# Rearranged step orders of four engines in a two-layer transformer kernel

## The edit

Only the strings change; every engine does the same steps as before, each once a batch. On all four engines the place where a turn begins moves: `S.2`, `S.3`, `Podd.0`, `Podd.1`, `Peven.1` and `O.0` stand now at the end of the turn of their own batch, and `f_xdT` and `f_F` at the end of the turn before (one prime fewer). Beside that, steps change places with their neighbours: on TensorE `V.0` goes behind `f_Wo`, `Podd.0` ahead of `Q.4`, `S.0` ahead of `t_x3T`; on VectorE `f_norm.0` and `f_quant.0` go ahead of `qrt.3` and `max.3`, and `f_quant.1` ahead of `rsums.1`, `qrt.4`, `max.4` and `max.5`; on GpSimd `qrope.3` goes ahead of `norm.1`, and `f_xd` ahead of `qrope.4`. In the tail the `z_` steps are woven anew into the eighth batch's, among them `z_down.9` and `z_down.10` ahead of `t_up.4` on TensorE, and each `z_out` closer behind its `z_rstd` on GpSimd. The lists of ScalarE are rearranged to match and left out below.

```diff
--- before.py
+++ after.py
...
 PE_ORDER = """
-    S.2' Podd.0' w.0' w.1' Q.5' Peven.1' O.0' S.3' Podd.1' f_xdT.0'' Q.6' f_F.0'' Peven.2' w.2' Q.7' w.3' S.4'
-    Podd.2' w.4' t_x2T.0'' w.5' O.1' Peven.3' X.0 S.5' Podd.3' w.6' w.7' t_QK.0'' Peven.4' O.2' t_V.0'' S.6' Podd.4'
-    O.3' w.8' t_SL.1'' t_SL.0'' O.4' Peven.5' t_Gp.0'' S.7' t_SG.0'' Podd.5' K.0 t_PL.0'' O.5' t_OL.0'' Peven.6' K.1
-    t_oLT.0'' Podd.6' t_Y3.0'' Peven.7' Q.0 O.6' Podd.7' Q.1 t_x3T.0'' S.0 O.7' t_LG.0'' w.9' V.0 Q.2 f_Wo.0'
-    f_Wo.1' S.1 t_pos.0'' Q.3 Peven.0 Q.4
+    w.0' Peven.2' S.4' Podd.2' Q.7' t_x2T.0'' O.1' w.1' X.0 Peven.3' w.2' S.5' Podd.3' t_QK.0'' O.2' w.3' w.4'
+    w.5' Peven.4' t_V.0'' S.6' Podd.4' w.6' O.3' t_SL.1'' t_SL.0'' O.4' Peven.5' t_Gp.0'' S.7' Podd.5' t_SG.0''
+    K.0 t_PL.0'' O.5' t_OL.0'' Peven.6' K.1 t_oLT.0'' w.7' w.8' w.9' Podd.6' t_Y3.0'' Peven.7' Q.0 O.6' Podd.7'
+    Q.1 S.0 t_x3T.0'' O.7' t_LG.0'' Q.2 f_Wo.0' f_Wo.1' V.0 S.1 Q.3 Peven.0 Podd.0 Q.4 t_pos.0'' S.2 Q.5 Peven.1
+    O.0 S.3 Podd.1 f_xdT.0' Q.6 f_F.0'
 """
 PE_TAIL = """
...
-    z_down.3' z_hT.5' z_down.4' t_x3T.0' z_hT.6' z_up.8' z_down.5' z_T.10' z_hT.7' t_LG.0' z_down.6' z_hT.8' z_up.9'
-    t_1hot.0' z_up.10' t_up.0' z_down.7' t_up.1' t_down.0' t_up.2' z_hT.9' t_down.1' z_down.8' z_hT.10' t_up.3'
-    t_down.2' z_down.9' t_up.4' t_down.3' t_up.5' z_down.10' t_down.4' t_up.6' t_down.5' t_up.7' t_down.6' t_down.7'
-    t_moe.0'
...
+    t_oLT.0' z_up.6' t_Y3.0' z_hT.5' z_T.8' z_up.7' z_down.4' z_e.9' z_T.9' t_x3T.0' z_up.8' t_LG.0' z_hT.6'
+    z_e.10' z_down.5' z_T.10' z_hT.7' t_1hot.0' z_up.9' t_up.0' z_down.6' z_up.10' z_hT.8' z_down.7' t_up.1'
+    t_down.0' t_up.2' t_down.1' z_hT.9' z_down.8' z_hT.10' t_up.3' t_down.2' z_down.9' z_down.10' t_up.4'
+    t_down.3' t_up.5' t_down.4' t_up.6' t_down.5' t_up.7' t_down.6' t_down.7' t_moe.0'
 """
...
 DVE_ORDER = """
-    max.8' max.9' qrt.7' rsums.4' xTlo.0 max.10' max.11' w.0' t_means.0'' t_kL.0'' rsums.5' w.1' t_vL.0'' max.12'
-    max.13' t_sL.1'' t_sL.0'' t_G.0'' rsums.6' t_sG.0'' max.14' max.15' krt.0 t_softG.0'' t_oL.0'' rsums.7' krt.1
-    w.2' w.3' w.4' t_stats.2'' qrt.0 t_norm.2'' qrt.1 w.5' max.0 max.1 t_route.0'' w.6' w.7' qrt.2 rsums.0
-    t_route.1'' w.8' w.9' f_stats.0' max.2 max.3 qrt.3 f_norm.0' f_quant.0' rsums.1 qrt.4 max.4 max.5 f_quant.1'
-    f_quant.2' rsums.2 qrt.5 max.6 max.7 qrt.6 f_stats.1' rsums.3 t_slot.0'' f_norm.1'
+    rsums.3' max.8' max.9' qrt.7' rsums.4' max.10' xTlo.0 max.11' w.0' t_means.0'' t_kL.0'' rsums.5' t_vL.0''
+    max.12' max.13' t_sL.1'' t_sL.0'' w.1' t_G.0'' t_sG.0'' t_softG.0'' w.2' rsums.6' max.14' max.15' krt.0 w.3'
+    t_oL.0'' rsums.7' krt.1 w.4' t_stats.2'' qrt.0 t_norm.2'' w.5' w.6' qrt.1 max.0 max.1 t_route.0'' w.7' w.8'
+    t_route.1'' rsums.0 qrt.2 f_stats.0' w.9' max.2 f_norm.0' f_quant.0' qrt.3 max.3 f_quant.1' rsums.1 qrt.4
+    max.4 max.5 f_quant.2' qrt.5 rsums.2 max.6 max.7 qrt.6 f_stats.1' t_slot.0'' f_norm.1'
 """
...
 POOL_ORDER = """
-    qrope.7' norm.6' brows.0'' f_norm.1'' w.0' f_res.0' norm.7' krope.0 t_stats.2'' qrope.0 qrope.1 norm.0 qrope.2
-    f_stats.0' f_norm.0' f_z.0' norm.1 qrope.3 qrope.4 f_xd.0' norm.2 qrope.5 f_stats.1' norm.3 norm.4 qrope.6
-    t_scatter.0'' norm.5
+    w.0' f_res.0' norm.7' krope.0 t_stats.2'' qrope.0 qrope.1 norm.0 qrope.2 f_stats.0' f_norm.0' f_z.0' qrope.3
+    norm.1 f_xd.0' qrope.4 norm.2 qrope.5 f_stats.1' norm.3 norm.4 qrope.6 t_scatter.0'' qrope.7 norm.5 brows.0''
+    norm.6 f_norm.1'
 """
 POOL_TAIL = """
-    f_norm.1'' qrope.7' norm.6' t_stats.2'' norm.7' t_scatter.0'' f_res.0' f_stats.0' f_norm.0' f_z.0' f_xd.0'
-    f_stats.1' f_norm.1' z_rstd.0' z_rstd.1' z_out.0' z_out.1' z_rstd.2' t_stats.2' z_rstd.3' z_out.2' z_out.3'
-    z_rstd.4' z_out.4' z_rstd.5' z_rstd.6' z_out.5' z_rstd.7' z_out.6' z_rstd.8' z_out.7' z_out.8' z_rstd.9'
-    z_rstd.10' z_out.9' z_out.10' t_stats.3'
+    t_stats.2'' norm.7' t_scatter.0'' f_res.0' f_stats.0' f_norm.0' f_z.0' f_xd.0' f_stats.1' z_rstd.0' z_out.0'
+    z_rstd.1' f_norm.1' z_out.1' z_rstd.2' t_stats.2' z_out.2' z_rstd.3' z_out.3' z_rstd.4' z_rstd.5' z_out.4'
+    z_rstd.6' z_out.5' z_rstd.7' z_out.6' z_rstd.8' z_out.7' z_rstd.9' z_out.8' z_rstd.10' z_out.9' z_out.10'
+    t_stats.3'
 """
...
```

More of the change, by code:

```diff
@@ L120 @@
+    w.5' Peven.4' t_V.0'' S.6' Podd.4' w.6' O.3' t_SL.1'' t_SL.0'' O.4' Peven.5' t_Gp.0'' S.7' Podd.5' t_SG.0''
+    K.0 t_PL.0'' O.5' t_OL.0'' Peven.6' K.1 t_oLT.0'' w.7' w.8' w.9' Podd.6' t_Y3.0'' Peven.7' Q.0 O.6' Podd.7'
+    Q.1 S.0 t_x3T.0'' O.7' t_LG.0'' Q.2 f_Wo.0' f_Wo.1' V.0 S.1 Q.3 Peven.0 Podd.0 Q.4 t_pos.0'' S.2 Q.5 Peven.1
+    O.0 S.3 Podd.1 f_xdT.0' Q.6 f_F.0'
 """
 PE_TAIL = """
-    S.2' Podd.0' Q.5' O.0' Peven.1' S.3' Podd.1' f_xdT.0'' Q.6' f_F.0'' Peven.2' S.4' Q.7' t_x2T.0'' Podd.2'
@@ L123 @@
[L123 to L127, removed]
@@ L128 @@
-    z_T.6' t_PL.0' z_down.2' t_OL.0' z_T.7' z_hT.4' t_oLT.0' z_e.9' z_up.6' z_T.8' t_Y3.0' z_e.10' z_up.7' z_T.9'
-    z_down.3' z_hT.5' z_down.4' t_x3T.0' z_hT.6' z_up.8' z_down.5' z_T.10' z_hT.7' t_LG.0' z_down.6' z_hT.8' z_up.9'
-    t_1hot.0' z_up.10' t_up.0' z_down.7' t_up.1' t_down.0' t_up.2' z_hT.9' t_down.1' z_down.8' z_hT.10' t_up.3'
-    t_down.2' z_down.9' t_up.4' t_down.3' t_up.5' z_down.10' t_down.4' t_up.6' t_down.5' t_up.7' t_down.6' t_down.7'
-    t_moe.0'
+    Q.7' Peven.2' S.4' Podd.2' t_x2T.0'' O.1' t_QK.0'' O.2' Peven.3' t_V.0'' S.5' t_SL.1'' Podd.3' t_SL.0''
@@ new lines @@
+    Peven.4' t_Gp.0'' S.6' t_SG.0'' Podd.4' t_PL.0'' O.3' t_OL.0'' Peven.5' t_oLT.0'' S.7' Podd.5' t_Y3.0''
+    Peven.6' O.4' O.5' t_x3T.0'' Podd.6' t_LG.0'' O.6' Peven.7' t_pos.0'' Podd.7' O.7' f_Wo.0' f_Wo.1' z_e.0'
+    z_e.1' z_e.2' z_e.3' z_T.0' z_e.4' z_T.1' z_e.5' z_up.0' z_T.2' f_xdT.0' f_F.0' z_up.1' z_e.6' z_T.3' z_hT.0'
+    z_up.2' z_T.4' t_x2T.0' z_hT.1' z_T.5' t_QK.0' z_down.0' t_V.0' z_e.7' z_hT.2' z_up.3' t_SL.1' z_up.4' z_hT.3'
+    t_SL.0' z_e.8' t_Gp.0' z_down.1' z_down.2' t_SG.0' z_T.6' z_hT.4' t_PL.0' z_up.5' z_T.7' t_OL.0' z_down.3'
@@ L133 @@
+    t_oLT.0' z_up.6' t_Y3.0' z_hT.5' z_T.8' z_up.7' z_down.4' z_e.9' z_T.9' t_x3T.0' z_up.8' t_LG.0' z_hT.6'
+    z_e.10' z_down.5' z_T.10' z_hT.7' t_1hot.0' z_up.9' t_up.0' z_down.6' z_up.10' z_hT.8' z_down.7' t_up.1'
+    t_down.0' t_up.2' t_down.1' z_hT.9' z_down.8' z_hT.10' t_up.3' t_down.2' z_down.9' z_down.10' t_up.4'
+    t_down.3' t_up.5' t_down.4' t_up.6' t_down.5' t_up.7' t_down.6' t_down.7' t_moe.0'
 """
 ACT_ORDER = """
-    PTodd.0' exp.4' exp.5' w.0' oT.0' w.1' PTeven.1' PTodd.1' f_xdTsb.0'' exp.6' exp.7' PTeven.2' w.2'
@@ L136 @@
[L136 to L139, removed]
+    w.0' PTodd.2' exp.8' exp.9' t_x2Tsb.0'' PTeven.3' w.1' oT.1' xT.0 w.2' PTodd.3' t_qL.0'' w.3' exp.10' exp.11'
@@ L140 @@
+    oT.2' PTeven.4' w.10' w.4' w.5' w.11' PTodd.4' oT.3' exp.12' exp.13' w.6' PTeven.5' t_expL.1'' oT.4'
+    t_expL.0'' t_expG.0'' w.12' PTodd.5' t_pLT.0'' t_pLT1.0'' exp.14' exp.15' PTeven.6' t_oLTsb.0'' w.7' t_oGT.0''
+    oT.5' PTodd.6' w.8' w.13' PTeven.7' kd.0 oT.6' PTodd.7' t_x3Tsb.0'' w.9' oT.7' exp.0 exp.1 t_lexp.0'' Vsb.0
+    exp.2 PTeven.0 exp.3 PTodd.0 exp.4 exp.5 PTeven.1 f_xdTsb.0' PTodd.1 exp.6 exp.7 PTeven.2 oT.0
 """
 ACT_TAIL = """
-    PTodd.0' exp.4' exp.5' PTeven.1' PTodd.1' f_xdTsb.0'' exp.6' exp.7' PTeven.2' oT.0' t_x2Tsb.0'' PTodd.2'
@@ L143 @@
[L143 to L147, removed]
@@ L148 @@
-    z_relu.5' z_relu.6' z_hi.8' z_hTs.4' z_hTs.5' z_hi.9' z_hTs.6' z_relu.7' t_x3Tsb.0' t_x3hi.0' z_relu.8' z_hi.10'
-    z_hTs.7' t_lexp.0' t_1hotsb.0' z_relu.9' z_relu.10' z_hTs.8' t_hid.0' t_hid.1' t_hid.2' z_hTs.9' z_hTs.10'
-    t_hid.3' t_hid.4' t_hid.5' t_hid.6' t_hid.7' t_moeT.0'
+    t_x2Tsb.0'' PTodd.2' oT.1' t_qL.0'' exp.8' exp.9' oT.2' PTeven.3' exp.10' PTodd.3' exp.11' PTeven.4'
+    t_expL.1'' t_expL.0'' PTodd.4' t_expG.0'' t_pLT.0'' t_pLT1.0'' exp.12' exp.13' PTeven.5' oT.3' t_oLTsb.0''
@@ new lines @@
+    t_oGT.0'' PTodd.5' exp.14' exp.15' oT.4' PTeven.6' oT.5' t_x3Tsb.0'' PTodd.6' oT.6' t_lexp.0'' PTeven.7'
+    PTodd.7' oT.7' z_hi.0' z_hi.1' z_relu.0' f_xdTsb.0' z_hi.2' z_hi.3' z_hTs.0' z_relu.1' z_hi.4' t_x2Tsb.0'
+    z_relu.2' z_hTs.1' t_qL.0' z_hTs.2' z_relu.3' t_expL.1' z_hi.5' z_relu.4' t_expL.0' z_hTs.3' z_hi.6' t_expG.0'
+    t_pLT.0' t_pLT1.0' z_relu.5' z_hTs.4' z_hi.7' t_oLTsb.0' t_oGT.0' z_hTs.5' z_hi.8' z_relu.6' z_relu.7'
+    t_x3Tsb.0' z_hi.9' t_x3hi.0' z_relu.8' z_hTs.6' t_lexp.0' z_hi.10' z_hTs.7' t_1hotsb.0' t_hid.0' z_relu.9'
@@ L151 @@
+    z_relu.10' z_hTs.8' t_hid.1' t_hid.2' z_hTs.9' t_hid.3' z_hTs.10' t_hid.4' t_hid.5' t_hid.6' t_hid.7'
+    t_moeT.0'
 """
 DVE_ORDER = """
-    max.8' max.9' qrt.7' rsums.4' xTlo.0 max.10' max.11' w.0' t_means.0'' t_kL.0'' rsums.5' w.1' t_vL.0'' max.12'
-    max.13' t_sL.1'' t_sL.0'' t_G.0'' rsums.6' t_sG.0'' max.14' max.15' krt.0 t_softG.0'' t_oL.0'' rsums.7' krt.1
-    w.2' w.3' w.4' t_stats.2'' qrt.0 t_norm.2'' qrt.1 w.5' max.0 max.1 t_route.0'' w.6' w.7' qrt.2 rsums.0
```

(14 more changed lines are left out.)

## The program it belongs to

```python
# x: (8, 256, 128)
x = layernorm(x + attention(x, Wq, Wkv, Wo, bo))        # 16 heads of 64, 4 kv heads, rotary positions
xq, xs = mx_quantize(x)                                 # blocks of 32: scale = max|x| / 7.5, then nearest on the fp6 grid
x = layernorm(x + (xq * xs) @ (wq * ws).T + bias)       # weight quantised in the same way
local = mha(x in segments of 64, 8 heads)
glob = mha(mean of each segment, 4 heads)
x = layernorm(x + local + repeat(glob, 64))
expert = argmax(softmax(x @ Wr + br))                   # 8 experts, hidden size 256
y = relu(x @ W1[expert] + b1[expert]) @ W2[expert] + b2[expert]
x = layernorm(x + y * max_prob)
```

## The kernel as it stood

| what | value |
|---|---|
| time, median of 3 (lowest to highest) | 549.66 us (548.78 to 549.84) |
| span of the profiled execution | 547.5 us |
| PE busy | 462.2 us (84%), 3563 matmuls |
| PEld busy | 350.7 us (64%) |
| DVE busy | 401.7 us (73%) |
| ACT busy | 302.1 us (55%) |
| POOL busy | 273.6 us (50%) |
| mean granted TensorE clock | 0.965 of full speed |

### Profiler output for the unedited kernel

One profiled execution on the slowest core, in us unless ns is written; L12 is line 12 of the kernel. 1 busy time (PEld: TensorE's weight loads), 2 busy tenths in 40 slices (PEclk: granted clock), 3 DMA queues, 4 the chain that ended last, 5 costly groups with the idle time before them and its releaser, 6 DMA issues.

```text
span 547.5 us, 11883 instructions
## 1 busy us (share of the span) xinstructions
PE 462.2 (84%) x3563; PEld 350.7 (64%) x3563; DVE 401.7 (73%) x1123; ACT 302.1 (55%) x913; POOL 273.6 (50%) x276
## 2 busy tenths in 40 slices
PE   1898878998799879987999799979996886688991
PEld 1675665677567756775677467746774565568991
DVE  2356788868876897689768976897679946477663
ACT  3378626674467457745774577456744662234520
POOL 3366354465455455545554556455536523114564
PEclk9999979999899999999999999998999979699997
DMA  7799100000000000000000000000000000220000
GB/s 206 238 274 272 26 1 1 1 22 1 2 11 21 1 0 10 19 1 0 10 19 1 0 10 19 0 0 10 11 2 0 12 2 10 61 52 12 26 27 17
DMA packets 31280, 19.24 MB, mean 35 GB/s; under 512 B 3094, under 2 KB 29759, under 8 KB 31245
## 3 DMA queue, kind: packets, MB, share of 16 engines
q1 hardware_dynamic: 30092, 16.94, 12.4%
q0 software_dynamic: 1152, 1.87, 1.1%
HBM read 8.67 MB, written 10.63 MB: 35 GB/s over the span
## 4 chain that ended last, share of the span: by engine, by line
issue 29%; DVE 26%; PE 22%; POOL 16%; ACT 3%; DMA 2%; DVEq 1%; SPq 1%; POOLq 0%; ACTq 0%
POOL probs L715 5%; DVE negmax L1468 4%; PE pS L872 3%; PE pO L900 3%; PE pP L886 3%; DVE qrt L1460 3%; POOL out L753 2%; POOL rstd L683 2%; POOL rows_by_expert L743 2%; DVE hot L1586 2%; ACT probs L1198 2%; POOL qrope L710 2%; PE pQ L801 1%; POOL xb L690 1%; POOL krope L704 1%
## 5 line engine op out<-in xcount | busy, mean ns | idle before, releaser
L715 POOL TENSOR_TENSOR probs<-probs,rsums 128x1024 f32<-128x1024 f32 x64 | 121.6, 1899 | 123.7 <-DVE rsums L1475 123.6
L1198 ACT ACTIVATE probs<-pS,negmax 128x256 f32<-128x256 f32 x256 | 117.9, 475 | 56.6 <-PE pP L886 28.6
L1206 ACT ACTIVATE probsT<-pP 128x512 f32<-128x512 f32 x128 | 76.9, 601 | 62.9 <-PE pP L886 62.4
L1468 DVE TENSOR_REDUCE negmax<-pS 128x2 f32<-128x512 f32 x128 | 82.3, 683 | 18.6 <-PE pS L872 18.0
L886 PE MATMUL pP<-cst,probs 128*128 128x128 f32 x512 | 84.4, 289 | 7.1 <-POOL probs L715 3.9
L886 PEld LDWEIGHTS pP<-cst,probs 128*128 128x128 f32 x512 | 55.9, 143 | 37.9 <-issue 25.7
L872 PE MATMUL pS<-kd,qrope 64*128 64x256 f32 x512 | 75.8, 416 | 3.5 <-ACT probs L1198 3.2
L900 PE MATMUL pO<-probsT,V 128*64 128x256 f32 x512 | 70.5, 397 | 1.3 <-ACT oT L1212 0.7
L872 PEld LDWEIGHTS pS<-kd,qrope 64*128 64x128 f32 x512 | 45.9, 193 | 20.2 <-ACT probs L1198 6.7
L1460 DVE TENSOR_TENSOR qrt<-pQ,cst 128x512 f32<-128x512 f32 x64 | 43.9, 685 | 13.2 <-PE pQ L803 13.0
L801 PE MATMUL pQ<-xT_hi,wq_hi 128*128 128x256 f32 x128 | 42.9, 335 | 12.5 <-DVE qrt L1460 11.6
(11 more groups left out here) (281 smaller groups left out, 948.8 us busy)
## 6 DMA issues: line engine op xcount, KB each, us to landing
rows_by_expert<-empty SPq DMA_DIRECT2D x8, 990.0 KB, 11.5
x_in<-in_L_attn_x SPq DMA_DIRECT2D x8, 128.0 KB, 2.2
w<-in_L_ffn_W SPq DMA_DIRECT2D x1, 1024.0 KB
x_res<-in_L_attn_x SPq DMA_DIRECT2D x8, 128.0 KB, 2.1
probs<-rows_by_expert SPq DMA_DIRECT2D x15, 66.0 KB, 1.8
wq<-in_L_attn_Wq SPq DMA_DIRECT2D x1, 512.0 KB, 5.0
wo<-in_L_attn_Wo SPq DMA_DIRECT2D x1, 512.0 KB
kd<-rows_by_expert SPq DMA_DIRECT2D x7, 66.0 KB, 1.9
```

The source lines that it names most:

```text
L715: g.tensor_tensor(probs[:, c % 2], probs[:, c % 2], rsums[:, c % 2, :].unsqueeze(2).to_broadcast([P, 2 * TT, N]), ALU.mult).then_inc(probs ...
L1198: s.activation(probs[:, pair % 2, k, :], pS[:, h, t * N:(t + 1) * N], ACT.Exp, bias=negmax[:, pair % 2, k:k + 1], accum_out=psums[:, pair ...
L1206: s.activation(probsT[:, c % 2, h, :], pP[:], ACT.Copy).then_inc((pTeven_ready, pTodd_ready)[h], 1)
L1468: v.tensor_reduce(negmax[:, pair % 2, h * TT:(h + 1) * TT], pS[:, h, :].rearrange("p (t k) -> p t k", k=N), AX.X, ALU.max, negate=True).th ...
```

## A guess before measuring

TensorE was taken to bound the loop, busy 49.27 of 55.00 us a turn. From 549.7 us, 1 us off for five looped turns and 1 us for the tail gave 547.7 us, range 542.0 to 553.5 us.

## On the chip

The edit saved 4.5% of the run time.

The changed kernel takes 524.31 us (median of four runs, 523.26 to 526.64) against 549.75 us of the kernel before (548.78 to 552.26) on the same chip: a ratio of 0.9552, with a 95% interval of 0.9516 to 0.9587. The span of the profiled execution fell from 547.5 to 524.4 us.

What follows compares the result with a forecast made beforehand.

Steps and rivals of the forecast that it cites:

- Only TensorE's idle time can move: Loop: step counts stay, TensorE is busy 49.27 of 55.00 us a turn, so only some 5.7 us a turn can move.
- three waits hold 4.6 us a turn: TensorE in the loop: waits for quantised rows, the norm behind their product and the query product's buffer, 16.2 / 3.5 us.
- I expect only 0.2 us of the 4.6 us a turn.: Loop: a shorter chain head is mostly handed back by later maxima of pair 2; 1 us won over five turns.
- a bound of the rounding's time: VectorE in the loop: the rounding ran from 246.29 to 248.34 us at least; the maxima of pair 2 now follow it.
- The sum: Whole kernel: 549.7 - 1 - 1 = 547.7 us, the loop's 1 us being 0.2 us over five looped turns.
- 1 us for the tail, for its last sorted blocks.: Tail from 460 us: moving z_down.10 ahead brings the last sorted blocks forward, 1 us won.
- The way to slower.: Loop: f_quant.1 delays rsums.1 and maxima about 2 us, TensorE waits at Peven.1 and S.3; 0.8 us a turn, 553.7 us; slower 0.32.

## Looking back

### Why the prediction was wrong

The prediction was 547.7 us, a gain of 2 us, in a range of 542.0 to 553.5 us; the kernel took 524.3 us, a gain of 25.4 us. It had the sign right and the size wrong by a factor of more than twelve.

**The main cause.** Short VectorE instructions that read two operands from SBUF stood still while GpSimd's 1.89 us scalings worked on SBUF, and the change takes them out of the way. With three words moved in VectorE's lists of the kernel before (the reciprocal sums `rsums.0`, `rsums.3` and, in the tail, `rsums.5`, each of which releases such a scaling, set behind the small steps that followed them) the kernel took 532.1 us against 550.9 us, 73% of the whole gain. With `rsums.3` alone moved it took 537.9 us against the same 550.9 us, half of the gain.

**"Only TensorE's idle time can move"; three waits hold 4.6 us a turn.** This was right as a place to look: in a turn at full granted clock TensorE's idle time fell from 5.7 to 4.3 us. The wait for the norm behind the product (1.9 us a turn) fell to 0.2 us when the sums alone were moved. The wait for the quantised rows (1.3 us) did not change by that; the rest of the new order removed it and put new waits for ScalarE's copies and exponentials (1.2 and 1.1 us) in its place.

**"I expect only 0.2 us of the 4.6 us a turn."** This is the step that failed. It took VectorE's steps at the lengths that they had and asked only in which order they stand, so every move looked like a swap that is handed back. But of VectorE's 43.9 us a turn, 3.9 were not work: with the same instructions the changed kernel's turn has 40.0. The rows to be read for this were there: a multiply of 16 elements a partition at 1.92 us, begun within 0.02 us of a GpSimd scaling, the write of two elements at 1.70 us, and the rounding's `zc` at 0.84 us beside neighbours of the same shape at 0.42 us. The last of them was quoted as a bound of the rounding's time and taken for its length. For the moves that it did weigh, the 0.2 us were about right in a steady turn: with the two sums of the loop alone moved a turn took 53.42 us, with the whole new order 53.21 us, both at full granted clock.

**The move of `rsums.3`.** The prediction did not speak of this step, which is itself 0.17 us long. Its move is worth 1.27 us a turn (55.00 to 53.73 us), as the step behind it, `slot`, stood just ahead of the norm that TensorE waited for. The sum also counted five turns, while the second layer's steps run in the turns from the third to the last and once more in the tail.

**1 us for the tail, for its last sorted blocks.** The tail's first part was put at nothing. There a multiply of 16 rows was held for 3.45 us, TensorE waited 3.50 us for it, and the granted clock fell to its lower level behind the wait (0.72 on average from 436 to 448 us). With the reciprocal sum that released the scaling moved, and nothing else, the kernel took 543.7 us against 549.4; 3.4 us of this are seen in that part of the tail. The sorted part, put back into its old order in the changed kernel, cost 2.3 us by the medians and 4.7 us in the traces of the part itself, in the direction forecast and two to five times the size.

**The way to slower.** It was to be that the reciprocal sum and the maxima behind `f_quant.1` come late and TensorE waits at `Peven.1` and `S.3`. In the turn at full clock it waited 0.30 us at `Peven.1` (0.51 us before) and not at all at `S.3`. New waits did come, but elsewhere: 1.2 us at `Podd.0`, which the change sets directly behind `Peven.0`, and 0.8 us at `S.4`. With the loop's two reciprocal sums put back into their old places in the changed kernel, a turn at full clock took 54.81 us, against 54.65 us for the same turn of the old loop: the loop's other moves gained nothing while those steps were held. So it came out as forecast that they hand back nearly all that they win, but partly by luck, as it goes to other waits than those named.

**What stays open.** About 7 us of the gain lie outside the three moves. The sorted part holds 2.3 to 4.7 us; the rest, in the first turns and the tail's first part, was not told apart. That a turn of the loop begins at other steps was not tried alone. And the clock is not explained: of the five turns from batch 1 to batch 6 it dropped in four in the changed kernel's profile (0.66 on average from 234 to 242 us, after 5.52 us busy of 6 at full clock), but in none with the three moves alone. The mean granted clocks of the timed runs are 0.950 to 0.960 in the changed kernel and 0.973 to 0.976 with the three moves, so part of what the rest of the new order wins may be lost again to the clock, and 73% may be too large a share for the three moves; the runs do not say whether the order causes the drop.

### What to carry to other kernels

Before weighing an order of steps, compare each VectorE instruction with others of its own shape. One that lasts several times as long and ends with a GpSimd instruction was standing still, and its time is not work. Put the step that releases a long GpSimd instruction behind the short VectorE steps with two SBUF inputs, above all behind those for which TensorE waits, and let steps that read PSUM run beside it. And before a difference between two executions is put down to an edit, compare the granted clock in the stretches that the edit left alone: turns of one and the same loop differed here by 1.2 to 1.6 us at different clocks.

### What the runs showed of the hardware

A VectorE instruction with two SBUF inputs did not slow down beside GpSimd's work but stopped: 128x16 took 1.91 us instead of 0.18, 128x2 took 1.70 instead of 0.16, and each ended within 0.05 us of GpSimd's 1.89 us multiply. The rotary product, which reads PSUM and one SBUF operand, took 0.69 and 0.68 us at 251.00 and 252.80 us of the kernel before, partly beside such a multiply, as it did elsewhere (685 ns on average). Nor was every step with two SBUF inputs held: a 128x16 multiply at 255.30 us took 0.18 us while GpSimd worked on a 128x2 reciprocal root of 0.70 us. The Trainium skill, in "SBUF — State Buffer", section "Who interferes with whom", says that VectorE's second read interface is GpSimd's too, that whichever starts first has it for its whole instruction, and that a VectorE instruction with at most one SBUF input outside the two-port modes is left alone. The two held rows and the rotary product agree; the multiply beside the reciprocal root, by the trace, does not.

What was not expected is that the hold can outlast one instruction. The 16x128 multiply, begun 0.05 us ahead of a scaling by the trace, was let through only when the third GpSimd instruction in a row had ended, after 3.45 us. By "whichever starts first" it should have gone ahead, so here the rule and the trace differ, and the trace decides. In the kernel with the loop's two sums moved, the same multiply, begun 0.20 us ahead of the scaling, was let through after that one, in 2.33 us, though two more GpSimd instructions followed as closely; what decides this is not known. And a single-input step was held as well: the clamp of `pw` (128x256) took 0.70 us beside two rotary sums on GpSimd, against 0.29 us in the changed kernel. The same section of "SBUF — State Buffer" counts `tensor_scalar`, which this step is, among the operations that can take both ports, so this agrees.
